# Two cross-attention layers and a gated feed-forward on eight cores: the last group in units of 256 tokens

**Trace summary.** How to read it: one execution, slowest core, us unless ns; L and a number is a source line. 1 busy time by engine, 2 the same in 40 slices (tenths; PEclk the granted TensorE clock), 3 DMA queues, 4 the chain that set the end, 5 groups by cost and what they waited for, 6 DMA issues and landing times.

```text
span 202.6 us, 6629 instructions; the slowest of 8 cores (200.0 to 202.6 us)
## 1 busy us (share of the span) xinstructions
PE 185.0 (91%) x2804; PEld 149.7 (74%) x2804; DVE 135.6 (67%) x275; ACT 126.1 (62%) x230; POOL 67.1 (33%) x114
## 2 busy tenths in 40 slices
PE   6958989999999998999999899999997989884995
PEld 6945767877777786777877688877775868773995
DVE  1370878988774897877759978884897992550162
ACT  2376598877774689776666786765676665431340
POOL 1219229065444065444400835200039100017500
PEclk9999999999999999999999999999997999997599
DMA  6996240300000000000000000000000000000101
GB/s 78 243 289 167 83 169 0 108 5 3 2 3 3 0 3 3 0 3 5 3 0 3 2 3 3 3 0 3 0 5 3 0 3 3 0 0 26 29 2 52
DMA packets 3821, 6.65 MB, mean 33 GB/s; under 512 B 944, under 2 KB 2352, under 8 KB 3792
## 3 DMA queue, kind: packets, MB, share of 16 engines
q1 hardware_dynamic: 3504, 6.23, 11.5%
q10 hardware_dynamic: 288, 0.00, 0.1%
HBM read 5.71 MB, written 0.52 MB: 31 GB/s over the span
## 4 chain that ended last, share of the span: by engine, by line
PE 64%; DVE 13%; ACT 7%; DMA 5%; issue 5%; POOL 4%; SPq 1%; ACTq 0%; DVEq 0%; POOLq 0%
PE proj_ps L549 11%; PE proj_ps L550 8%; PE proj_ps L551 8%; PE scores_ps L607 8%; PE heads_ps L634 6%; DMA wv_raw<-in_wv 5%; PE turn_ps L621 5%; PE sum_ps L549 4%; PE sum_ps L551 3%; PE heads_ps L688 3%; PE sum_ps L550 3%; POOL z L255 3%; DVE row_max L465 3%; DVE probs L468 2%; ACT probsT L359 2%
## 5 line engine op out<-in xcount | busy, mean ns | idle before, releaser
L465 DVE TENSOR_REDUCE row_max<-scores_ps 128x8 f32<-128x512 f32 x32 | 22.1, 689 | 21.6 <-PE scores_ps L607 21.6
L370 ACT ACTIVATE heads_hi<-heads_ps 128x512 fp32r<-128x512 f32 x32 | 19.1, 597 | 23.2 <-PE heads_ps L634 23.2
L474 DVE TENSOR_REDUCE row_sum<-probs 128x8 f32<-128x512 f32 x32 | 21.9, 683 | 11.0 <-ACT probs L364 10.3
L247 POOL TENSOR_TENSOR var_eps<-mean_var,eps_sb 128x4 f32<-128x4 f32 x6 | 1.2, 202 | 78.3 <-DVE mean_var L445 78.3
L607 PEld LDWEIGHTS scores_ps<-keys,queries 64*64 64x64 f32 x1024 | 18.2, 137 | 11.1 <-issue 6.5
L607 PE MATMUL scores_ps<-keys,queries 64*64 64x64 f32 x1024 | 22.7, 227 | 0.7 <-ACT queries L354 0.7
L478 DVE TENSOR_TENSOR probs<-probs,row_inv 128x512 f32<-128x512 f32 x32 | 22.2, 695 | 1.1
L468 DVE TENSOR_TENSOR probs<-scores_ps,row_max 128x512 f32<-128x512 f32 x32 | 22.1, 692 | 1.1
L354 ACT ACTIVATE keys<-proj_ps 128x512 f32<-128x512 f32 x32 | 18.9, 593 | 6.1 <-PE proj_ps L551 5.9
L364 ACT ACTIVATE probs<-probs 128x512 f32<-128x512 f32 x32 | 20.0, 625 | 3.4 <-DVE probs L468 3.4
L485 DVE TENSOR_TENSOR heads_lo<-heads_ps,heads_hi 128x512 fp32r<-128x512 f32 x32 | 21.8, 681 | 0.3 <-ACT heads_hi L370 0.2
(11 more groups left out here) (111 smaller groups left out, 391.6 us busy)
## 6 DMA issues: line engine op xcount, KB each, us to landing
wq_raw<-in_wq SPq DMA_DIRECT2D x2, 512.0 KB, 7.6
wo_raw<-in_wo SPq DMA_DIRECT2D x2, 512.0 KB, 8.2
wk_raw<-in_wk SPq DMA_DIRECT2D x1, 512.0 KB, 6.7
wv_raw<-in_wv SPq DMA_DIRECT2D x1, 512.0 KB, 9.7
wp_raw<-in_wp SPq DMA_DIRECT2D x1, 512.0 KB, 5.5
out_y<-xs SPq DMA_DIRECT2D x8, 64.0 KB, 1.5
c_raw<-in_ctxT SPq DMA_DIRECT2D x1, 384.0 KB, 11.5
wk_raw<-in_wk SPq DMA_DIRECT2D x1, 384.0 KB, 8.5
```

Source lines behind the costliest of these rows:

```text
L465: dve.tensor_reduce(top, sc, AX_X, ALU.max).then_inc(max_done, 1)
L474: dve.tensor_reduce(row_sum[:, s % 2, :], e, AX_X, ALU.add).then_inc(norm_sum_done, 1)
```

**Old kernel.**

| what | value |
|---|---|
| time, median of 3 runs (lowest to highest) | 203.86 us (203.68 to 205.98) |
| the profiled execution: time, span of its slowest core | 204.36 us, 202.6 us |
| PE (TensorE matmul) busy | 185.0 us, 91% of the span |
| DVE (VectorE) busy | 135.6 us, 67% |
| ACT (ScalarE) busy | 126.1 us, 62% |
| POOL (GpSimd) busy | 67.1 us, 33% |
| chain that ended last: PE, DVE, ACT, POOL | 64%, 13%, 7%, 4% |

**Task.**

```python
def _attn(x, ctx, Wq, Wk, Wv, Wo, bo):      # 16 heads of 64, sequences of 64 tokens
    q, k, v = x @ Wq, ctx @ Wk, ctx @ Wv     # each split into heads
    attn = softmax(einsum('bihd,bjhd->bhij', q, k) * DHEAD ** -0.5)
    return einsum('bhij,bjhd->bihd', attn, v).reshape(b, n, INNER) @ Wo + bo
h = _ln(x, g1, be1)
x = _attn(h, h, Wq1, Wk1, Wv1, Wo1, bo1) + x
h = _ln(x, g2, be2)
x = _attn(h, context, Wq2, Wk2, Wv2, Wo2, bo2) + x      # context: 96 features
h = _ln(x, g3, be3)
a, gate = split(h @ Wp + bp)                             # 512 each
x = a * gelu(gate) @ W2 + b2 + x
```

**Patch.** The last group's steps run duo by duo: both halves of the heads for the first 256 tokens, then both for the second. The projections of its second head half are cut by duo; its output sum, the turn of that sum, the residual and the last norm come in two parts each. After the last step the engines' orders are rewritten. The norm of the second duo takes its scaling and its low part on VectorE, and the table of Gelu is asked for ahead of the last copy of probabilities.

```diff
+BY_DUO = [(i, half) for d in (0, 1) for half in (0, 1) for i in (2 * d, 2 * d + 1)]
+LAST = ALL_GROUPS - 1
+LAST_STEP = GSTEPS * LAST
+NORMS = [(k // 2, k % 2, 0, GPAIRS) for k in range(5)] + [(2, 1, 0, 2), (2, 1, 2, 2)]
+SUMS = [(G, 0, GPAIRS) for G in range(LAST)] + [(LAST, 0, 2), (LAST, 2, 2)]
 def next_units(s):
     half = s // 4 + 1
-    if half >= HALVES:
-        return []
-    first = 4 * (half % 2) + 2 * (s % 2)
-    return [("k" if s % 4 < 2 else "q", half // 2, c) for c in (first, first + 1)]
+    if half < HALVES - 1:
+        first = 4 * (half % 2) + 2 * (s % 2)
+        return [("k" if s % 4 < 2 else "q", half // 2, c, None) for c in (first, first + 1)]
+    if s in (LAST_STEP, LAST_STEP + 1):
+        return [("kq"[s - LAST_STEP], LAST, HCH + c, 0) for c in range(HCH)]
+    if s < LAST_STEP + 6:
+        n = s - LAST_STEP - 2
+        return [("kq"[n // 2], LAST, HCH + 2 * (n % 2) + c, 1) for c in (0, 1)]
+    return []
...
-for _h in range(HALVES):
+for _h in range(HALVES - 2):
     for _c in range(HCH):
...
+for _s, _h, _d in ((LAST_STEP + 4, HALVES - 2, 0), (LAST_STEP + 6, HALVES - 1, 0), (LAST_STEP + 7, HALVES - 2, 1),
+                   (STEPS, HALVES - 1, 1)):
+    OUT_AT.setdefault(_s, []).extend((_h, _c, _d) for _c in range(HCH))
...
-SUM_TURN_AT = {GSTEPS * G + 10: G for G in range(ALL_GROUPS - 1)}
+SUM_TURN_AT = {GSTEPS * m + 10: m for m in range(LAST)} | {STEPS - 1: LAST}
...
 # GpSimd, after the steps
-            ln_rstd(LNS - 1)
-            ln_z(LNS - 1)
-            h_low_part(LNS - 1)
-            add_bias(1)
+            ln_rstd(5)
+            ln_z(5)
+            h_low_part(5)
+            add_bias(2)
+            ln_rstd(6)
+            add_bias(3)
 # ScalarE, after the steps
             heads_high(STEPS - 2)
+            act.activation(table_out[:, :], minus_half[:, 0:1], ACT.Gelu)
             probsT_copy(STEPS - 1)
+            heads_high(STEPS - 1)
             gelu(0, 0)
             gelu(0, 1)
-            heads_high(STEPS - 1)
+            sum_copy(4)
+            ln_out(5)
             gelu(1, 0)
-            sum_copy(ALL_GROUPS - 1)
             gelu(1, 1)
-            ln_out(LNS - 1)
+            ln_out(6)
             for d, j in ((2, 0), (2, 1), (3, 0), (3, 1)):
                 gelu(d, j)
 # VectorE, after the steps
             heads_low(STEPS - 2)
+            add_residual(LAST)
+            ln_stats(5)
             dve.wait_ge(small_loaded, 32)
+            heads_low(STEPS - 1)
             gate_up(0, 0)
             gate_up(0, 1)
-            heads_low(STEPS - 1)
+            add_residual(4)
+            ln_stats(6)
             gate_up(1, 0)
-            add_residual(ALL_GROUPS - 1)
-            ln_stats(LNS - 1)
+            ln_z(6)
             gate_up(1, 1)
-            for p in range(PAIRS // 2):
+            for p in (0, 1):
+                y_out(p)
+            h_low_part(6)
+            for p in (2, 3):
                 y_out(p)
 # TensorE, after the steps
             heads(STEPS - 2)
-            for half, c in OUT_AT[STEPS]:
-                output(half, c)
+            turn(STEPS - 1)
             gate_and_up(0, 0)
-            turn(STEPS - 1)
+            heads(STEPS - 1)
             gate_and_up(0, 1)
-            heads(STEPS - 1)
+            for chunk in OUT_AT[STEPS]:
+                output(*chunk)
+            ln_turn(5)
             gate_and_up(1, 0)
-            for half, c in OUT_AT[STEPS + 1]:
-                output(half, c)
+            sum_turn(4)
             gate_and_up(1, 1)
-            sum_turn(ALL_GROUPS - 1)
             for p in (0, 1):
                 down(p)
-            ln_turn(LNS - 1)
+            ln_turn(6)
             for p in (2, 3):
                 down(p)
```

More of the change, by code:

```diff
@@ L38 @@
 HALVES = 2 * ALL_GROUPS
-LNS = 3 * GROUPS
+BY_HALF = [(i, half) for half in (0, 1) for i in range(GPAIRS)]
+BY_DUO = [(i, half) for d in (0, 1) for half in (0, 1) for i in (2 * d, 2 * d + 1)]
+LAST = ALL_GROUPS - 1
+LAST_STEP = GSTEPS * LAST
+NORMS = [(k // 2, k % 2, 0, GPAIRS) for k in range(5)] + [(2, 1, 0, 2), (2, 1, 2, 2)]
+LNS = len(NORMS)
+Z_AFTER = [sum(n for _, _, _, n in NORMS[:k + 1]) for k in range(LNS)]
+H_LO_AFTER = [z // 2 for z in Z_AFTER]
+SUMS = [(G, 0, GPAIRS) for G in range(LAST)] + [(LAST, 0, 2), (LAST, 2, 2)]
@@ L53 @@
+    if s < LAST_STEP + 6:
+        n = s - LAST_STEP - 2
+        return [("kq"[n // 2], LAST, HCH + 2 * (n % 2) + c, 1) for c in (0, 1)]
+    return []
+FIRST_UNITS = [("k", 0, c, None) for c in range(HCH)] + [("q", 0, c, None) for c in range(HCH)]
 PROJ = list(FIRST_UNITS)
 for _s in range(STEPS):
-    PROJ += next_units(_s) + [("v", _s, 0)]
+    PROJ += next_units(_s) + [("v", _s, 0, None)]
 NTH = {unit: n for n, unit in enumerate(PROJ)}
 OUT_AT = {}
-for _h in range(HALVES):
+for _h in range(HALVES - 2):
@@ L87, in step_of, with half_of @@
 def step_of(s):
[L89 to L98, removed]
+    G = s // GSTEPS
+    return (G // GROUPS, G % GROUPS) + (BY_DUO if G == LAST else BY_HALF)[s % GSTEPS]
+def half_of(s):
+    return 2 * (s // GSTEPS) + step_of(s)[3]
 def block_kernel(nc, x, ctxT, wq, wk, wv, wo, bo, wp, bp, w2, b2, ln_g, ln_b, out):
@@ L186, in duo_cols, with norm_cols, unit_cols @@
             return slice(d * DTOK, (d + 1) * DTOK)
-        def group_pairs(g):
-            return slice(g * GPAIRS, (g + 1) * GPAIRS)
+        def norm_cols(k):
+            _, g, first, n = NORMS[k]
+            return slice(g * GTOK + first * P, g * GTOK + (first + n) * P)
+        def unit_cols(d):
+            return slice(0, GTOK) if d is None else duo_cols(d)
         def lo_ready(n, a, half):
@@ L253, in ln_z @@
                 pool.wait_ge(ln_turned, k)
-                for i in range(GPAIRS):
-                    pool.tensor_scalar(z[:, i, :], xs[:, k % 2 * GPAIRS + i, :], mean_var[:, i, 0:1],
+                _, g, first, n = NORMS[k]
+                for i in range(first, first + n):
+                    pool.tensor_scalar(z[:, i, :], xs[:, g * GPAIRS + i, :], mean_var[:, i, 0:1],
                                        rstd[:, i:i + 1], ALU.subtract, ALU.mult).then_inc(z_done, 1)
@@ L259, in h_low_part @@
                 pool.wait_ge(h_hi_done, k + 1)
-                for i in range(GTOK // PIECE):
-                    cols = slice(k % 2 * GTOK + i * PIECE, k % 2 * GTOK + (i + 1) * PIECE)
+                for start in range(norm_cols(k).start, norm_cols(k).stop, PIECE):
+                    cols = slice(start, start + PIECE)
                     pool.tensor_tensor(h_lo[:, cols], h_raw[:, cols], f32(h_hi[:, cols]), ALU.subtract)\
@@ L290, in split, with add_bias @@
                         .then_inc(split_lo[n], 1)
-            def add_bias(g):
-                if g == 0:
+            def add_bias(d):
+                if d == 0:
                     pool.wait_ge(b2_loaded, 16)
[L295 to L300, removed]
+                pool.wait_ge(z_done, Z_AFTER[4 if d < 2 else d + 3])
+                pairs = slice(2 * d, 2 * d + 2)
+                pool.tensor_tensor(xs[:, pairs, :], xs[:, pairs, :],
+                                   b2_row[:, :].unsqueeze(1).to_broadcast([P, 2, P]), ALU.add)\
+                    .then_inc(bias_added, 1)
             ln_rstd(0)
@@ L334, in ln_out @@
             def ln_out(k):
-                a, cols = k // 2, group_cols(k % 2)
+                a, _, first, n = NORMS[k]
+                cols = norm_cols(k)
                 act.wait_ge(ln_turned, k + 1)
-                act.activation(h_raw[:, cols], turn_ps[:, :, :].rearrange("p a b -> p (a b)"), ACT.Identity,
+                act.activation(h_raw[:, cols], turn_ps[:, first:first + n, :].rearrange("p a b -> p (a b)"), ACT.Identity,
                                scale=g_col[:, a:a + 1], bias=be_col[:, a:a + 1]).then_inc(h_done, 1)
@@ L345, in proj_copy @@
                 n = NTH[unit]
-                kind, where, c = unit
+                kind, where, c, d = unit
+                src = proj_ps[n % 2][:, 0:HCOL if d is None else DTOK]
                 act.wait_ge(proj_full, n + 1)
@@ L372, in heads_high, with sum_copy @@
                     .then_inc(heads_hi_done, 1)
-            def sum_copy(G):
-                if G == 0:
+            def sum_copy(m):
+                G, first, n = SUMS[m]
+                cols = slice(first * P, (first + n) * P)
+                if m == 0:
                     act.wait_ge(small_loaded, 32)
-                act.wait_ge(out_full, CHUNKS * (G + 1))
-                wait(act, sum_turned, G)
-                act.activation(sum_sb[:, :], sum_ps[:, :], ACT.Identity, bias=bo_col[:, G // 2:G // 2 + 1])\
+                act.wait_ge(out_full, CHUNKS * (m + 1))
+                wait(act, sum_turned, m)
+                act.activation(sum_sb[:, cols], sum_ps[:, cols], ACT.Identity, bias=bo_col[:, G // 2:G // 2 + 1])\
                     .then_inc(sum_copied, 1)
@@ L402, in _ @@
                 units = next_units(s)
-                for unit in units[:1]:
```

(88 more changed lines are left out.)

27 lines of the change are left out of this document (16 added, 11 removed).

**Outcome.** The edit saved 3.1% of the run time.

| | before | after |
|---|---|---|
| median (lowest to highest), 4 runs each | 204.48 us (203.68 to 205.98) | 198.03 us (197.33 to 198.53) |
| ratio, 95% interval | | 0.969 (0.965 to 0.973) |
| profiled execution: time, span | 204.36, 202.6 us | 198.28, 196.5 us |
| PE, DVE, ACT, POOL busy | 185.0, 135.6, 126.1, 67.1 us | 181.0, 136.8, 127.7, 65.6 us |
| from the first scores to the last result, 8 cores | 179.2 to 181.1 us | 173.3 to 174.9 us |

The last row leaves out loads and stores, whose start and end differ by 1 to 2 us from core to core; it is read from the timelines of all cores and is the steadiest number in this study.

A forecast was written before the change was run, and what follows sets the result against it. TensorE was taken to bound the kernel's end, with one large hole; 203.9 - 6.5 (hole) - 2.1 (moved output products) + 0.9 (their charge) + 1.6 (net new waits) = 197.8 us, range 195.3 to 200.6.

The forecast's parts named there:

- The hole: TensorE idle behind the second group's output sum, residual and norm: 3.8 us idle plus about 2.75 of low clock, about 6.5 us.
- 1 us was forecast, for the gating on VectorE: Near the end, the third down product was to wait about 1 us for VectorE's gating.
- Its feed-forward can fill the second duo's norm: Last group: the first duo gets residual and statistics early, so its feed-forward products fill TensorE during the second duo's norm.
- Output products moved out of the tail into the steps: Five chunks of output products behind the loop become two chunks' worth; about 2.1 us leave the tail.
- the charge: 0.9 us added for what the steps, paced by VectorE, cannot hide of moved output products, and for extra small copies.
- Old waits: Old gaps near the end, 1.1 us, said to go, set against the new waits: net 1.6 us added.
- The new wait ahead of the last transpose of probabilities: TensorE waits there for the first duo's heads, copy, low part and residual: about 1.7 us idle.
- The way to slower: New wait drops clock to 0.50, later gaps keep it: tail 10 us longer, about 208 us; slower by over 2%: 0.04.

**Why the prediction was right in its number, and where it was not.**

The forecast was 197.8 us (195.3 to 200.6), the time 198.03 us against 204.48, a ratio of 0.969 (0.965 to 0.973). The main cause was named: TensorE's hole behind the last residual is closed, because the last norm comes in two short pieces. With the last norm put back to 512 tokens at a time and onto GpSimd, and all else of the change kept, the kernel takes 201.91 us, so this part is worth 3.9 us of the 6.4; its trace shows waits of 2.2 and 1.2 us on TensorE where the changed kernel has one of 0.7. With the norm in two pieces and both on GpSimd it takes 198.34 us, so the cut alone is enough. The chain from the last residual to the normed, split operand is 4.9 us instead of 10.1. (A duo is 256 tokens; the core's third and fourth duo are the last group.)

The rest was read from the two traces and not run by itself. Counted from the first scores, on a core of each kernel whose clock did not fall ahead of it (core 1 before, core 0 after), the last residual starts at 159.2 and 157.8 us, the third duo's first feed-forward product at 169.3 and 163.6, and the last result ends at 179.5 and 173.5. So 4.3 us of 6.0 lie between the residual and that product, 1.4 ahead of it and 0.3 behind. The 1.4 us are the second duo's last feed-forward products, which stood ahead of the turn of the last sum and now stand behind it, where they help to fill the norm; everything else ahead of the residual adds up to about nothing.

Point by point:

- **The hole, said to be worth 6.5 us, 3.8 of idle time and 2.75 of fallen clock: the mechanism held.** What is left of it is 0.7 us ahead of the third down product; 1 us was forecast, for the gating on VectorE, and the trace shows the wait ending with the addition that stands behind the gating. The two parts of the 6.5 us are not two separate prices: with the norm whole, cores whose clock fell in the hole took 177.2 us from the first scores to the last result and those whose clock did not 177.0, since at the full clock TensorE only waited longer for the low part (1.2 us instead of 0.2). The chain of the norm sets the length of the hole.
- **"Its feed-forward can fill the second duo's norm", the third duo's products under the fourth duo's norm: this step failed.** In the changed kernel the fourth duo's norm ends at 181.88 us and the third duo's first product starts at 182.83. What fills the norm is the second duo's feed-forward and the down products, all of the first group. With the third duo held back until both norms are done, the profiled execution shows no wait for it; the time of that kernel, 199.93 us, was too scattered (198.84 to 201.41) to settle it by itself.
- **Output products moved out of the tail into the steps, 2.1 us gained less a charge of 0.9: the charge was mis-sized.** Compared with the cores of before whose clock did not fall there, the steps got only 0.2 us longer, from the first scores to the last maximum (143.5 us for 143.3). But what was put into the last step pushes the last-but-one heads back by 1.3 us, so 1.5 us are paid, not 0.9. The products that were moved furthest ahead fill a wait of 1.1 us that no term of the forecast names; behind it the clock of the kernel before fell on three of eight cores and made their steps 0.8 us longer. The moved products of the last step and the new wait, which belong together, were then tested as one: with the old order of the steps and only the tail duo by duo (and the fourth duo's root early on GpSimd) the kernel takes 196.60 us, and a core's work from the first scores to the last result 173.4 to 173.5 us, the same as on a core of the changed kernel whose clock did not fall (173.3 to 173.5). The order of the steps, both halves of the heads for 256 tokens, brings nothing.
- **Old waits, 1.1 us said to go: they went.** In the trace they are 0.8 us for Gelu's gate and 0.4 us for the low part of the heads. Gelu's table, loaded in 1.28 us, starts to load at 167.99 us in place of 170.42; what that alone is worth was not run.
- **The new wait ahead of the last transpose of probabilities, said to be 1.7 us: it is 1.9 us, and it costs more than itself on some cores.** On three of eight the granted clock fell to 0.50 behind it, and they need 174.9 us from the first scores to the last result in place of 173.4. With one feed-forward product put in front of the transpose the wait is 0.2 us, no core falls in the tail, all take 172.7 to 172.8 us, and the time is 197.02 us.
- **The way to slower, a clock that falls at the new wait and stays low: it half happened.** It fell on three cores, but it was back at 1.00 some 3.3 us later, with full work on TensorE, so it cost 1.6 us and not the 10 that were named. Had it stayed low, 10 would have been too little: from that transpose to the last result is 23.5 us at the full clock, almost all of it work of TensorE.
- **VectorE's part in the norm stood in no term, and no reason was given; in the changed kernel that did no harm.** With the fourth duo's scaling put back on GpSimd it takes 1.58 us instead of 0.61, and the kernel 198.34 us. On the kernel before, though, the same move alone brings 3.4 us (200.59 us), since there the norm was the hole.

That the number came so close was partly luck, as errors offset each other: 0.6 us too much credit for the moved products and the fallen clock on three cores on one side, and on the other a hole that was larger than the idle time counted for it. From the end of the second down product (181.33 us) to the start of the third (186.49) the kernel before spent 5.2 us, of which the forecast counted 3.8. The rest went to four transposes of the norm that came one by one as GpSimd gave them; in the changed kernel the same four, in two pairs, take 0.38 us a pair.

**What to carry to other kernels.**

When a serial chain at the end of a kernel starves the main engine, cut the chain by data until one piece is shorter than the independent work that stands behind its start; here half the tokens did it, and a faster engine for a link of it was then worth nothing (198.34 us without it, 198.03 with it). Look at what fills the hole in the trace before reordering the work ahead of it: the order of the steps looked like the heart of this change and could be left as it was. After cutting, walk each in-order queue once more: with the steps in their old order a root of 0.9 us behind another piece's low part cost 5.5 us (202.13 to 196.60 us), of which 2.9 us are the wait alone, on cores whose clock did not fall (176.3 to 173.4 us from the first scores to the last result).

**What the hardware showed that was not expected.**

Behind a wait of 1.9 us on TensorE, after work in 1.55 of 2.00 us (core 3, 164 to 166 us) and with full work behind it, the granted clock fell from 1.00 to 0.50 on three of eight cores and stayed at 1.00 on five, in one execution; the stretch at the low clock, some 3.3 us, cost 1.6 us. Three other kernels with the same wait show it in their profiled executions on two or three of eight cores each. With the norm whole, waits of 2.2 and 1.2 us close together let it fall on three cores of eight, where it cost only 0.2 us, as the work that it slowed stood ahead of another wait; with the hole of the kernel before, 3.8 us of idle time in four pieces, all eight fell. A wait of 1.1 us in the kernel before was followed by a fall on three of eight. The Trainium skill's page "TensorE: Matmul & The Clock Gate" gives under "What's actually happening" a half-rate level of 1.2 GHz and a full one of 2.4 GHz; the rows with 0.50 and 1.00 agree.

GpSimd started nothing out of order: with the steps in their old order the fourth duo's statistics ended at 179.61 us, and the first instruction of its root started at 182.47, right behind the bias that stood ahead of it in GpSimd's order. The Trainium skill's page "TensorE: Matmul & The Clock Gate" says in "Architectural detail" that ScalarE, VectorE and GpSimd take their queues strictly first in, first out, GpSimd in each of its cores; this trace agrees.
